# Making the first scan tile's parameters and step sizes inside the last feed-forward tile

**Profiler page.** How to read it: one execution, slowest core, us unless ns; L and a number is a source line. 1 busy time by engine, 2 the same in 40 slices (tenths; PEclk the granted TensorE clock), 3 DMA queues, 4 the chain that set the end, 5 groups by cost and what they waited for, 6 DMA issues and landing times. The chain is left out here.

```text
span 2027.7 us, 25794 instructions
## 1 busy us (share of the span) xinstructions
PE 1868.1 (92%) x7414; PEld 826.8 (41%) x7414; DVE 1625.9 (80%) x2596; ACT 1087.7 (54%) x1511; POOL 697.9 (34%) x474
## 2 busy tenths in 40 slices
PE   7898999999999999999999997798889877789998
PEld 4441332332322322323676663333333333356665
DVE  6878998998998988974556666999999999955654
ACT  5552665666665666674244335766576657333321
POOL 3561000001100000010000015999999999800000
PEclk9996998999998999999999997899999999899999
DMA  4850222122221122203210003455545545400000
GB/s 134 175 129 13 62 51 42 45 43 44 46 45 44 43 48 38 48 12 122 82 42 21 22 23 118 126 143 136 135 121 142 137 122 164 99 6 16 22 21 21
DMA packets 100394, 147.13 MB, mean 73 GB/s; under 512 B 15089, under 2 KB 54401, under 8 KB 98721
## 3 DMA queue, kind: packets, MB, share of 16 engines
q1 hardware_dynamic: 100256, 145.42, 28.6%
HBM read 114.69 MB, written 30.29 MB: 71 GB/s over the span
## 5 line engine op out<-in xcount | busy, mean ns | idle before, releaser
L840 DVE TENSOR_REDUCE mx<-max_bank 128x1 f32<-128x512 f32 x960 | 618.1, 687 | 65.0 <-PE max_bank L749 64.7
L826 ACT ACTIVATE probs<-score_bank 128x1024 f32<-128x1024 f32 x512 | 496.9, 1021 | 289.7 <-PE score_bank L763 288.8
L749 PE MATMUL max_bank<-ks,qs 96*128 96x512 bf16 x960 | 336.0, 390 | 0.0
L763 PE MATMUL score_bank<-qs,ks 99*128 99x512 bf16 x1024 | 313.6, 388 | 14.5 <-issue 10.4
L1639 PE MATMUL ys_bank<-outs,rec_diag 128*128 128x512 f32 x512 | 260.2, 642 | 67.3 <-POOL outs L1582 43.5
L1574 POOL TENSOR_TENSOR ring<-u,bc 128x1024 f32<-128x1024 f32 x128 | 300.6, 2359 | 0.4 <-DMA bc<-bc_scr 0.3
L809 PE MATMUL o_bank<-probs,vg 128*32 128x512 f32 x2048 | 275.5, 610 | 0.5 <-ACT probs L826 0.5
L1780 ACT ACTIVATE a_bank<-dt,decay_s 128x512 f32<-128x512 f32 x256 | 170.7, 686 | 150.5 <-DVE ring L1904 98.1
L1582 POOL TENSOR_TENSOR outs<-ring,bc 128x1024 f32<-128x1024 f32 x102 | 239.9, 2352 | 13.6 <-DVE ring L1904 13.6
L1252 PE MATMUL y_bank_f<-wpr_f,hid_f 128*128 128x256 f32 x1024 | 236.4, 379 | 0.0
L703 POOL CAST neg_parts<-neg_max 16x128 bf16<-16x128 f32 x31 | 8.7, 282 | 639.1 <-DVE neg_max L853 639.1
(11 more groups left out here) (233 smaller groups left out, 1933.7 us busy)
## 6 DMA issues: line engine op xcount, KB each, us to landing
bc<-bc_scr SPq DMA_DIRECT2D x128, 512.0 KB, 5.0
qk_parts<-parts SPq DMA_DIRECT2D x128, 96.0 KB, 1.9
qs<-qk_parts SPq DMA_DIRECT2D x128, 64.0 KB, 4.3
o_scr<-o_sb SPq DMA_DIRECT2D x32, 256.0 KB, 2.0
ks<-qk_parts SPq DMA_DIRECT2D x16, 384.0 KB, 4.7
xn_s<-xn_scr SPq DMA_DIRECT2D x8, 515.0 KB, 6.3
x<-in_x_dram SPq DMA_DIRECT2D x8, 512.0 KB, 4.3
ks<-qk_parts SPq DMA_DIRECT2D x16, 256.0 KB, 3.5
```

The lines of the kernel that those rows point to most:

```text
L749: nc.tensor.matmul(max_bank[(r + a) % MB][:], qs[r][0:SROWS, half, j, qt * P:(qt + 1) * P], ks[r][0:SROWS, j, kh * TW:(kh + 1) * TW], star ...
L763: mm = nc.tensor.matmul(score_bank[pair][:, j % 2], ks[r][0:MROWS, j, kt * P:(kt + 1) * P], qs[r][0:MROWS, qh, j, :], start=True, stop=True)
L826: nc.scalar.activation(probs[:, s % 2, 2 * pair:2 * pair + 2], score_bank[pair][:], ACT.Exp, scale=SOFTMAX_SCALE).then_inc(probs_ready, 1)
L840: nc.vector.tensor_reduce(mx[:, a // HU, a % HU:a % HU + 1], max_bank[(r + a) % MB][:], AX_X, ALU.max)\
```

**Starting point.**

- median of three runs: 2026.62 us (2025.83 to 2028.26)
- the profiled execution's own time: 2029.69 us
- its span in the trace: 2027.7 us
- TensorE busy: 1868.1 us, 92%
- VectorE busy: 1625.9 us, 80%
- ScalarE busy: 1087.7 us, 54%
- GpSimd busy: 697.9 us, 34%
- TensorE's granted clock, whole span: 0.957

**Reference program.**

```python
x = x + attention(layernorm(x))
x = x + ffn(layernorm(x))      # square(relu(x @ W_fc.T)) @ W_proj.T, then 5 spike steps per element
x = x + scan(layernorm(x))
x = x + ffn(layernorm(x))

def scan(x):                   # d = 256, N = 16, K = 4 taps, R = 64
    params = (x @ W_params.T)                          # R step-size columns, then N of B and N of C
    dt = softplus(params[..., :R] @ W_dt.T + b_dt)
    u = silu(causal_conv(x @ W_x.T, conv_w))           # 4 taps, per feature
    h_t = exp(dt*A) * h_(t-1) + B_tilde * B_t * u_t    # per feature and each of N states
    y_t = sum_n C_t * h_t
    return ((y + u * D) * silu(x @ W_z.T)) @ W_out.T
```

**Modification.** On TensorE the parameters' product now comes after the first half of the last tile's output products (blocks 0 and 2), the step sizes' products after block 1, and the transposes of the last normalised tile before the last two taps of the second half of u. ScalarE no longer waits for all output products before it splits the step sizes; the norm's guess moves behind the softplus, the eviction of the last normalised tile between the two SiLUs, and the table load for exponentials to the scan's beginning. SyncE no longer waits for the last two stores of normalised tiles at the block's end. Four tiles get memory of their own, or memory that outlives the block.

```diff
--- before.py
+++ after.py
@@ -1108,7 +1108,7 @@
     begun = {n: m.sb(n, shape, dt, side="right") for n, shape, dt in (
         ("d_diag", [P, DC, P], F32), ("rec_diag", [P, DC * NS, P], F32), ("ones", [P, 1], F32),
         ("small_any", [P, 1], F32), ("small_int", [1, 1], I32), ("par", [R + 2 * NS, TW], F32),
-        ("dt", [P, 2, DC, TW], F32), ("u0", [P, DC, TW], F32), ("bc", [P, BC, 2, TW], F32))}
+        ("dt", [P, 2, DC, TW], F32), ("u0", [P, DC, TW], F32), ("bc", [P, BC, 2, TW], F32), ("xn_out_sb", [P, 2, DC, TW], F32))}
     begun.update({n: m.sem(n + "_s") for n in (
         "exp_a", "decay_set", "small_summed", "consts_set", "taps_set", "diag_set", "bc_out_done", "par_made", "par_kept",
         "u_made", "u_kept", "dt_made", "split", "soft_made", "soft_step", "one_made")})
@@ -1169,12 +1169,12 @@
                  "par_kept", "u_made", "u_kept", "dt_made", "split", "soft_made", "soft_step", "one_made", "bc_in",
                  "xn_out", "xn_in", "pads_out"))
             neg_a, a_col, is_small, not_small, a_den, a_rec = (w["decay"][:, i] for i in range(6))
-            e_part, relu_part, log_part = (hid[:, 2 * i:2 * i + 2] for i in range(3))
+            e_part, relu_part, log_part = (m.sb(n + tag, [P, DC, TW]) for n in ("e_part", "relu_part", "log_part"))
             LOADS = 16 * len(more_loads)
             par_bank, dt_banks, u_banks = hid_bank[0], hid_bank[1:3], (hid_bank[3], hid_bank[0])
             more_in = m.sem("more_in" + tag)
             forth = TokenNorm(m, x, ident, tag + "s")
-            xn_out_sb = m.sb("xn_out_sb", [P, 2, DC, TW])
+            xn_out_sb = begun["xn_out_sb"]
             pads = m.sb("pads", [P, DC, TAPS - 1])
         block = ctx.enter_context(nc.Block())
 
@@ -1207,8 +1207,6 @@
                 sp.wait_ge(more_in, LOADS)
                 for t in range(XN):
                     sp.wait_ge(xn_in[t], 16)
-                for t in (NT - 2, NT - 1):
-                    sp.wait_ge(xn_out[t % 2], 16 * (t // 2 + 1))
                 for n in range(BC):
                     sp.wait_ge(bc_in[n], 16)
             if out is not None:
@@ -1253,6 +1251,31 @@
                 if f == FC - 1:
                     mm.then_inc(y_ready, 1)
 
+            def parameters():
+                pe.wait_ge(more_in, LOADS)
+                pe.wait_ge(xn_in[0], 16)
+                pe.wait_ge(hid_kept, NT * FC - BANKS + 1)
+                for c in range(DC):
+                    mm = nc.tensor.matmul(par_bank[0:R + 2 * NS], w["wpar"][:, c], xn_scan[:, 0, c, TAPS - 1:TAPS - 1 + TW],
+                                          start=(c == 0), stop=(c == DC - 1))
+                mm.then_inc(par_made, 1)
+
+            def step_sizes():
+                pe.wait_ge(par_kept, 1)
+                pe.wait_ge(hid_kept, NT * FC)
+                for f in range(DC):
+                    nc.tensor.matmul(dt_banks[f][:], w["wdt"][:, f * P:(f + 1) * P], begun["par"][0:R], start=True, stop=True)\
+                        .then_inc(dt_made, 1)
+
+            def scan_input(f, taps):
+                for tap in taps:
+                    for c in range(DC):
+                        mm = nc.tensor.matmul(u_banks[f][:], w["wtap"][:, tap, c, f * P:(f + 1) * P],
+                                              xn_scan[:, 0, c, tap:tap + TW],
+                                              start=(tap == 0 and c == 0), stop=(tap == TAPS - 1 and c == DC - 1))
+                if taps[-1] == TAPS - 1:
+                    mm.then_inc(u_made, 1)
+
             for t in range(NT):
                 if t:
                     pe.wait_ge(own.kept, DC * t)
@@ -1275,29 +1298,20 @@
                     elif t:
                         pe.wait_ge(own.kept, DC * t)
                     own.turn(nc, pe, t, turn_bank)
+                last = begun is not None and t == NT - 1
+                if last:
+                    parameters()
                 for b in (1, 3):
                     for f in range(FC):
                         project(t, f, b)
+                    if last and b == 1:
+                        step_sizes()
             if begun is not None:
-                pe.wait_ge(more_in, LOADS)
-                pe.wait_ge(xn_in[0], 16)
-                for c in range(DC):
-                    mm = nc.tensor.matmul(par_bank[0:R + 2 * NS], w["wpar"][:, c], xn_scan[:, 0, c, TAPS - 1:TAPS - 1 + TW],
-                                          start=(c == 0), stop=(c == DC - 1))
-                mm.then_inc(par_made, 1)
-                pe.wait_ge(par_kept, 1)
-                for f in range(DC):
-                    nc.tensor.matmul(dt_banks[f][:], w["wdt"][:, f * P:(f + 1) * P], begun["par"][0:R], start=True, stop=True)\
-                        .then_inc(dt_made, 1)
                 pe.wait_ge(taps_set, TAPS + DC)
-                for f in range(DC):
-                    for tap in range(TAPS):
-                        for c in range(DC):
-                            mm = nc.tensor.matmul(u_banks[f][:], w["wtap"][:, tap, c, f * P:(f + 1) * P],
-                                                  xn_scan[:, 0, c, tap:tap + TW],
-                                                  start=(tap == 0 and c == 0), stop=(tap == TAPS - 1 and c == DC - 1))
-                    mm.then_inc(u_made, 1)
+                scan_input(0, (0, 1, 2, 3))
+                scan_input(1, (0, 1))
                 forth.turn(nc, pe, NT - 1, turn_bank)
+                scan_input(1, (2, 3))
                 pe.wait_ge(decay_set, 8)
                 pe.wait_ge(soft_made, DC)
                 nc.tensor.matmul(dt_banks[0][0:1, 0:1], begun["small_any"][:], begun["ones"][:], start=True, stop=True)\
@@ -1340,7 +1354,6 @@
                 act.wait_ge(par_made, 1)
                 nc.scalar.activation(begun["par"][:], par_bank[0:R + 2 * NS], ACT.Copy).then_inc(par_kept, 1)
 
-                act.wait_ge(y_ready, NT * BLOCKS)
                 for f in range(DC):
                     act.wait_ge(dt_made, f + 1)
                     nc.scalar.activation(e_part[:, f], dt_banks[f][:], ACT.Abs, bias=w["b_dt"][:, f:f + 1]).then_inc(split, 1)
@@ -1349,7 +1362,6 @@
                 for f in range(DC):
                     act.wait_ge(split, 2 * f + 1)
                     nc.scalar.activation(e_part[:, f], e_part[:, f], ACT.Exp, scale=-1.0).then_inc(split, 1)
-                forth.guess(nc, act, NT - 1)
                 nc.scalar.preload_act_table_set("natural_log")
                 act.wait_ge(consts_set, 2)
                 for f in range(DC):
@@ -1357,12 +1369,14 @@
                     nc.scalar.activation(log_part[:, f], e_part[:, f], ACT.Ln, bias=begun["ones"][:]).then_inc(split, 1)
                 for f in range(DC):
                     nc.scalar.activation(dt_banks[f][:], e_part[:, f], ACT.Identity, bias=begun["ones"][:]).then_inc(one_made, 1)
+                nc.scalar.preload_act_table_set("natural_log_exp_and_others")
+                forth.guess(nc, act, NT - 1)
                 forth.scale(nc, act, NT - 1, NT - 1)
                 for f in range(DC):
                     act.wait_ge(u_made, f + 1)
                     nc.scalar.activation(begun["u0"][:, f], u_banks[f][:], ACT.Silu).then_inc(u_kept, 1)
-                nc.scalar.preload_act_table_set("natural_log_exp_and_others")
-                keep_forth(NT - 1)
+                    if f == 0:
+                        keep_forth(NT - 1)
 
         @block.vector
         def _(dve):
@@ -1740,6 +1754,8 @@
             def exp_tables():
                 nc.scalar.preload_act_table_set("natural_log_exp_and_others")
 
+            exp_tables()
+
             def soft_split(t, f, bank):
                 act.wait_ge(dt_made, DC * t + f + 1)
                 if t:
```

**Estimate beforehand.** The passage was taken as bound by a chain through TensorE into ScalarE, then a store. Moving the scan's start from 1237.20 to about 1231.1 us gave 2026.6 - 6.1 = 2020.5 us, range 2017.6 to 2023.4.

**After the run.** The edit hardly moved the run time (-0.35%).

Over 20 runs of each, the changed kernel took 2022.43 us (median, 2013.2 to 2026.71), the kernel before 2028.54 us (2025.83 to 2032.56). The two medians are 6.1 us apart. The ratio over all the runs is 0.9965, with an interval of 0.9955 to 0.9976; in microseconds, by the median of before, that is 7.1 less, between 4.9 and 9.1. The profiled execution took 2022.32 us, with a span of 2020.3 us.

What follows compares the result with a forecast made beforehand.

Steps and rivals of the forecast that it cites:

- The end of the block is the last of several chains: Feed-forward block's end: a chain through TensorE into ScalarE, then a store, sets the scan's start, 1237.20 us before.
- The store's landing: Block's end: the last normalised tile's store, issued at 1232.91 us, 4.3 us before the scan began; now nobody waits for it.
- TensorE's wait of 0.9 us for the evicted parameters, covered by products: TensorE between last products and taps: about 0.9 us of waiting for the parameters' eviction, now covered; taps end near 1230.0 us.
- Transposes just in time: Last normalised tile on TensorE: scaled by 1224.6 us, while TensorE arrives near 1225.2 us, so its transposes aren't late.
- The passing of the blocks, estimated at 0.3 to 0.8 us: From the last SiLU (0.6 us) to the scan: a passing of 0.3 to 0.8 us, scan starting near 1231.1 us.
- The table load at the scan's start is hidden: Scan's start on ScalarE: load (1.28 us) plus one exponential, about 2.0 us, fits before VectorE's start at 3.5 us.
- An earlier start reaches the end: Scan's first 93 us: GpSimd busy 92.8, VectorE 87.3 us, so starting 6.1 us earlier should shorten the whole kernel.

**Why the prediction was right, and which terms were off.**

The kernel went from 2028.54 to 2022.43 us: 6.1 us less by the medians, 7.1 us (4.9 to 9.1) by the ratio over all runs. The main cause is that the feed-forward block ends sooner. The eviction and the store of the last normalised tile stood behind the last SiLU and were awaited; now they run beside the last tap products, and nobody awaits the store. From a mark in the last feed-forward tile (the start of GpSimd's product `rec_diag`) to VectorE's first scan operation, called the passage, it takes 29.48 us instead of 35.73 us, and a second profile of each kernel gave 29.47 and 35.76 us. The forecast was 6.1 us less. Its 2020.5 us lie 1.9 us below the measured time because it started from the median of three runs, 2026.62 us. Starts below are counted from the mark and given in the time of the trace of before; the entry is the first instruction of the scan.

- *The end of the block is the last of several chains.* Right. Step by step the passage was 35.73 us before, 33.66 us with the wait for the stores alone taken out, 32.57 us with the early products (and ScalarE's order that goes with them) as well, and 29.48 us with the last normalised tile's transposes, eviction and table load also moved: 2.07, 1.09 and 3.09 us. The place of the last normalised tile is the largest piece. Put back singly into the changed kernel, the three cost 1.37, 1.56 and 3.09 us; these needn't add up to the 6.25 us, since the chains overlap. The norm's guess and ScalarE's dropped wait had no run of their own.
- *A chain that the forecast didn't name.* With the early products put back, 1.09 of the 1.56 us came from a second SiLU that ended later, and 0.49 us because SyncE waited 1.1 us for the loads of the B and C rows, which start from the same parameters. In the changed kernel these loads were over in time, so the forecast lost nothing by it.
- *The store's landing, the leading term of the forecast by its size (4.3 us from issue to the scan's start).* True, but not a separate gain: taking the wait alone out of the kernel before shortened the passage by 2.07 us. The kernel then took 2027.49 us, no measurable gain (ratio 0.9997, 0.9988 to 1.0007), but at a lower clock (all ten runs below 0.956, 22 of the 28 of the kernel before at 0.956 or more). The forecast didn't split its sum, so it wasn't hurt; my expectation for that run (3.5 us) was. The entry stood 1.28 us behind the start of the store's issue, which itself takes 0.52 us, and not 0.8 us as reckoned, and VectorE started 4.44 us behind the entry instead of 3.52 us while the store's bytes were still moving.
- *TensorE's wait of 0.9 us for the evicted parameters, covered by products.* Right in kind, and the taps ended where the forecast put them (1229.97 us against 1230.0), but with some luck. Eight records of 0.44 us are 3.5 us and not 3.4, which leaves 0.8 us, and the row of the kernel before gives 0.68 us of idle time. The transposes, put at 1.0 us, held the taps up for only 0.87 us, and the two slips cancel.
- *Transposes just in time.* Right, with nothing to spare: the tile was scaled at 1224.96 us (forecast 1224.6), TensorE's first weight load for the transposes came 0.1 us later, and the transposes ran from 1225.50 us (forecast 1225.2; its own terms, 24 records of 0.44 us from 0.9 us before 1215.85, make 1225.5), with no idle time ahead of them.
- *The passing of the blocks, estimated at 0.3 to 0.8 us.* No row stood behind this estimate. The scan began 0.26 us after the last SiLU ended, at 1230.87 us (forecast 1231.1). Where SyncE ended last, in the kernel before and the four edited ones, it began 0.5 us after SyncE's last wait.
- *The table load at the scan's start is hidden.* Right: 1.28 us of load, and VectorE started 3.58 us after the entry, where it was 3.52 us.
- *An earlier start reaches the end.* Right for what the change moves, though one pair of profiles seemed to say otherwise: there the scan took 4.2 us more and the stages ahead 5.35 us less. Profiling both unedited kernels once more gave scans of 548.44 us (before) and 548.14 us (changed) at a clock of 0.93 in both. The timed 7.1 us (4.9 to 9.1) agrees with the 6.25 us of the passage. A different clock is unlikely to make it: over the whole span the median granted clock was 0.9565 in the 20 runs of the changed kernel and 0.957 in 28 runs of the kernel before. The differences between executions go with this clock; so does the spread of the changed kernel's runs over 13.5 us: its shortest (2013.2 us) had a granted clock of 0.965 over the whole span, its longest (2026.71 us) 0.952. Why its runs spread wider than the 6.7 us of the kernel before was not tried.

**What to carry to other kernels.**

At the boundary of two blocks, look for the last finisher of every engine and move work off the longest chain until several end together; each part here was worth 1.4 to 3.1 us beside the others. The removed wait by itself shortened the passage by 2.1 us, which the timed runs couldn't show. Count the transfers that the block's end waits for among the finishers: with the early products put back, the loads of the B and C rows ended last. A store that nobody needs at the boundary should be issued early as well as not awaited: still moving at the entry, it went with a start of VectorE that was 0.5 to 0.9 us later behind that entry. Compare short stretches from a mark to a mark, since stages that weren't touched moved by up to 4.5 us between two executions of one kernel.

**What the runs showed of the hardware.**

VectorE's first operation in the scan came 3.5 to 3.7 us after the scan's first instruction (the entry) wherever the 512 KB store of the last normalised tile had moved its bytes by then or within 0.5 us of it (four kernels), and 4.44 and 4.11 us after it in the two kernels where its bytes moved until 1.5 us behind the entry (the wait alone taken out; the last tile's steps put back behind the SiLUs). A small transfer on the instruction queue moved along: it began about 1.25 us behind the entry in the first four kernels and 2.0 us behind it in those two. VectorE started 2.1 to 2.5 us after its beginning each time. That the one delays the other is a reading of the rows; no run took the store's bytes away to test it.

The scan began 0.26 us after the last operation where ScalarE ended the block, and 0.5 us after SyncE's last wait where SyncE did. A store's issue on SyncE took 0.52 us by itself, so an issue that nobody awaits still put the entry 1.28 us behind its start; awaited, with 512 KB to land, it put the entry 4.17 to 4.27 us behind.

The shorter passing also changed TensorE's clock at the scan's start. Its first products there, in the timelines of before and of the changed kernel:

```profile
1237.37 3.70 PE L1598 MATMUL work<-xn_s,wpar_s 128*96 128x512 f32 x4 [6.52 <-PEq L1149]
```

```profile
1225.71 1.93 PE L1612 MATMUL work<-xn_s,wpar_s 128*96 128x512 f32 x4 [0.97 <-PEq L1149]
```

Before, TensorE stood idle for 6.52 us between the blocks, and these four records took 3.70 us at a granted clock of 0.50 (1.2 GHz); in the changed kernel it stood idle for 0.97 us, and they took 1.93 us at 1.00 (2.4 GHz). VectorE's first operation doesn't use them, and what this is worth to the scan wasn't tried.

The same unedited kernel reached the same mark at 1204.97 and 1200.52 us in two executions, and TensorE's granted clock in the scan was 0.94 and 0.93. Over the changed kernel's two profiles it was 0.91 and 0.93, with 550.50 and 548.14 us for the same work: a hundredth or two of the mean clock goes with 2 us here although TensorE isn't the busiest engine of the scan.
